# Graph layer and attention on one core: y transposed into the bank of the spread scales, O scaled and split by four heads, new orders on all engines

## What was changed

- `y_back` transposes both halves of y into `ps_r`, one after the other, instead of into the two banks of `ps_g`. The first half waits until ScalarE has copied the spread scales of the item before, the second until VectorE has formed the first half's residual. `spread_scales` in turn waits until the residuals of the next item's y are formed.
- VectorE's scaling of O, ScalarE's copy to its high part and GpSimd's subtraction for its low part are each done in four pieces of 128x256 per item instead of two of 128x512, and `project_o` waits for each piece.
- `last_qk` waits for the previous item's first result instead of the next item's first residual; `transpose_h2` waits for the previous item's results.
- All tables of places are new.

```diff
@@ -611,22 +611,24 @@
 
 FRAME = 100 * H
 FIRST = 400
-PE_AT = {"y0": -1187, "y1": -1083, "h0": -907, "h1": -881, "qk0a": -660, "qk0b": -595, "v0a": -554, "v0b": -461,
-    "v1a": -341, "v1b": -271, "qk1a": -204, "qk1b": -190, "qk2a": -167, "qk2b": 16, "qk3a": 518, "qk3b": 543, "p00":
-    1818, "p10": 1823, "p01": 1882, "p11": 1996, "S0": -284, "S1": 142, "S2": 501, "S3": 721, "PV0": 553, "PV1": 569,
-    "PV2": 1752, "PV3": 1771, "R0": 843, "R1": 1715}
-ACT_AT = {"n0": -1161, "n1": -925, "h0": -889, "h1": -824, "qk0": -570, "v0": -477, "v1": -320, "qk1": -296, "qk2":
-    -143, "qk3": 535, "W0": 1031, "W1": 1596, "O0": 1114, "O1": 1789}
-DVE_AT = {"x0": -1185, "x1": -1090, "m0": -1177, "m1": -1059, "h0": -843, "h1": -815, "qk0": -600, "v0": -524, "v1":
-    -380, "qk1": -327, "qk2": -229, "qk3": 626, "I0": 689, "I1": 1247, "O0": 1028, "O1": 1393, "r0": 1851, "r1": 2030}
-POOL_AT = {"n0": -1075, "n1": -1062, "v0": -671, "v1": 164, "O0": 853, "O1": 1765, "bias": 1560, "bn": 1561}
-SP_AT = {"load": 682, "store0": 1670, "store1": 2762}
-ACT_EXP = (-318, -232, -230, -106, 180, 232, 299, 366, 421, 434, 800, 837, 987, 1095, 1148, 1179)
-ACT_HIGH = (-270, -123, 247, 257, 289, 339, 401, 419, 509, 512, 901, 996, 1093, 1147, 1239, 1290)
-DVE_ADD = (-397, -333, -326, -325, -284, -206, -2, 245, 444, 501, 598, 602, 811, 883, 1055, 1065)
-DVE_ZERO = (-385, -289, -227, -204, -132, -8, 340, 515, 552, 690, 838, 876, 891, 910, 1189, 1200)
-POOL_SPLIT = (-2, 0, 297, 472, 480, 489, 510, 517, 606, 671, 740, 762, 801, 980, 1030, 1282)
-SP_TURN = (-159, -88, 25, 38, 122, 140, 181, 263, 351, 371, 411, 446, 629, 939, 1073, 1116)
+PE_AT = {"y0": -1132, "y1": -1122, "h0": -915, "h1": -904, "qk0a": -610, "qk0b": -559, "v0a": -558, "v0b": -477,
+    "v1a": -465, "v1b": -233, "qk1a": -137, "qk1b": -120, "qk2a": -107, "qk2b": -103, "qk3a": 469, "qk3b": 601, "p00":
+    1625, "p10": 1827, "p01": 1860, "p11": 1935, "S0": -290, "S1": -101, "S2": 135, "S3": 742, "PV0": 611, "PV1": 677,
+    "PV2": 1516, "PV3": 1550, "R0": 949, "R1": 1618}
+ACT_AT = {"n0": -925, "n1": -691, "h0": -639, "h1": -628, "qk0": -519, "v0": -421, "v1": -229, "qk1": -66, "qk2": 64,
+    "qk3": 627, "W0": 988, "W1": 1764, "O0": 1118, "O1": 1175, "O2": 1779, "O3": 1826}
+DVE_AT = {"x0": -1075, "x1": -969, "m0": -1042, "m1": -940, "h0": -792, "h1": -771, "qk0": -588, "v0": -516, "v1":
+    -362, "qk1": -328, "qk2": -170, "qk3": 688, "I0": 734, "I1": 1324, "O0": 891, "O1": 977, "O2": 1724, "O3": 1790,
+    "r0": 2034, "r1": 2164}
+POOL_AT = {"n0": -1110, "n1": -986, "v0": -631, "v1": -275, "O0": 785, "O1": 883, "O2": 1561, "O3": 1660, "bias":
+    1546, "bn": 1247}
+SP_AT = {"load": 479, "store0": 1801, "store1": 2153}
+ACT_EXP = (-258, -169, 46, 81, 123, 131, 283, 374, 577, 583, 609, 944, 1057, 1132, 1192, 1323)
+ACT_HIGH = (-82, -20, 79, 163, 212, 273, 385, 398, 592, 666, 784, 1035, 1066, 1133, 1297, 1364)
+DVE_ADD = (-468, -441, -431, -350, -245, -231, -97, -11, 307, 326, 498, 732, 835, 851, 1014, 1015)
+DVE_ZERO = (-371, -303, -275, -216, 185, 212, 298, 351, 711, 750, 936, 946, 958, 1069, 1101, 1137)
+POOL_SPLIT = (-194, -121, -91, -48, 98, 178, 265, 299, 426, 651, 683, 717, 720, 849, 1169, 1188)
+SP_TURN = (-583, -544, -417, -315, -306, 9, 43, 121, 167, 186, 190, 538, 541, 640, 721, 931)
 QK_BANK = (1, 0, 1, 0)
 H_BANK = (1, 0)
 
@@ -845,11 +847,9 @@
             wait_alone(pool, p_hi_act, g + 1)
             pool.tensor_tensor(prob16[:, h % 4, 1], prob[:, h % PROBS], prob16[:, h % 4, 0], ALU.subtract).then_inc(p_lo_ready, 1)
 
-        def ot_low(i, u, half):
-            n = 2 * (2 * i + u) + half
-            wait_alone(pool, ot_hi_ready, n + 1)
-            pool.tensor_tensor(ot[:, 1, 2 * half:2 * half + 2].rearrange("p k n -> p (k n)"), ot_raw[:, half],
-                               ot[:, 0, 2 * half:2 * half + 2].rearrange("p k n -> p (k n)").bitcast(F32),
+        def ot_low(i, u, c):
+            wait_alone(pool, ot_hi_ready, KT * (2 * i + u) + c + 1)
+            pool.tensor_tensor(ot[:, 1, c], ot_raw[:, c // 2, c % 2 * N:c % 2 * N + N], ot[:, 0, c].bitcast(F32),
                                ALU.subtract).then_inc(ot_lo_ready, 1)
 
         apply_bn(0, 0)
@@ -861,9 +861,9 @@
                     normaliser(i, u, t)
                 if at == POOL_AT[f"v{t}"]:
                     split_v(i, u, t)
-            for half in range(2):
-                if at == POOL_AT[f"O{half}"]:
-                    ot_low(i, u, half)
+            for c in range(KT):
+                if at == POOL_AT[f"O{c}"]:
+                    ot_low(i, u, c)
             for h in range(H):
                 if at == POOL_SPLIT[h]:
                     split_prob(i, u, h)
@@ -903,12 +903,11 @@
             act.wait_ge(scale_in_psum, n + 1)
             act.activation(ot_raw[:, half], ps_r[:], ACT.Copy).then_inc(scale_copied, 1)
 
-        def ot_high(i, u, half):
+        def ot_high(i, u, c):
             b = 2 * i + u
             wait_past(act, projected, NT * b)
-            act.wait_ge(ot_raw_ready, 2 * b + half + 1)
-            act.activation(ot[:, 0, 2 * half:2 * half + 2].rearrange("p k n -> p (k n)"), ot_raw[:, half],
-                           ACT.Copy).then_inc(ot_hi_ready, 1)
+            act.wait_ge(ot_raw_ready, KT * b + c + 1)
+            act.activation(ot[:, 0, c], ot_raw[:, c // 2, c % 2 * N:c % 2 * N + N], ACT.Copy).then_inc(ot_hi_ready, 1)
 
         def softmax_exp(i, u, h):
             g = H * (2 * i + u) + h
@@ -936,11 +935,11 @@
                     h2t_high(i, u, half)
                 if at == ACT_AT[f"W{half}"]:
                     copy_scale(i, u, half)
-                if at == ACT_AT[f"O{half}"]:
-                    ot_high(i, u, half)
             for t in range(KT):
                 if at == ACT_AT[f"qk{t}"]:
                     qk_high(i, u, t)
+                if at == ACT_AT[f"O{t}"]:
+                    ot_high(i, u, t)
             for h in range(H):
                 if at == ACT_EXP[h]:
                     softmax_exp(i, u, h)
@@ -957,10 +956,11 @@
         def residual_one(i, u, t):
             b = 2 * i + u
             n = NT * b + t
+            wait_past(dve, result_ready, n - 2 * NT + 1)
             if t == 0:
                 dve.wait_ge(landed[u], 32 * (i + 1))
             dve.wait_ge(y_in_psum, n + 1)
-            dve.scalar_tensor_tensor(out=x1[:, u, t], in0=ps_g[:, t], scalar=0.0, in1=x_in[:, t],
+            dve.scalar_tensor_tensor(out=x1[:, u, t], in0=ps_r[:], scalar=0.0, in1=x_in[:, t],
                                      op0=ALU.max, op1=ALU.add).then_inc(x1_ready, 1)
 
         def row_moments(i, u, t):
@@ -1020,18 +1020,19 @@
             dve.wait_ge(exp_ready, HH * (n + 1))
             dve.reciprocal(row_inv[:, half], row_sum[:, u, half]).then_inc(row_inv_ready, 1)
             dve.wait_ge(nonzero_ready, HH * (n + 1))
-            wait_past(dve, ot_lo_ready, n - 1)
+            wait_past(dve, ot_lo_ready, 2 * (n - 1))
             dve.wait_ge(row_inv_ready, n + 1)
             dve.scalar_tensor_tensor(out=ot_raw[:, half].rearrange("p (t h d) -> p t h d", t=NT, h=HH),
                                      in0=nonzero[:, u, half].unsqueeze(3).to_broadcast([P, NT, HH, HD]), scalar=0.0,
                                      in1=row_inv[:, half].unsqueeze(3).to_broadcast([P, NT, HH, HD]),
                                      op0=ALU.is_gt, op1=ALU.mult).then_inc(row_scale_ready, 1)
 
-        def ot_scaled(i, u, half):
-            n = 2 * (2 * i + u) + half
-            dve.wait_ge(scale_copied, n + 1)
-            dve.wait_ge(pv_in_psum, 2 * (n + 1))
-            dve.tensor_tensor(ot_raw[:, half], ps_o[:], ot_raw[:, half], ALU.mult).then_inc(ot_raw_ready, 1)
+        def ot_scaled(i, u, c):
+            b = 2 * i + u
+            cols = slice(c % 2 * N, c % 2 * N + N)
+            dve.wait_ge(scale_copied, 2 * b + c // 2 + 1)
+            dve.wait_ge(pv_in_psum, KT * b + 2 * (c // 2) + 2)
+            dve.tensor_tensor(ot_raw[:, c // 2, cols], ps_o[:, cols], ot_raw[:, c // 2, cols], ALU.mult).then_inc(ot_raw_ready, 1)
 
         def residual_two(i, u, t):
             wait_past(dve, stored[t], 16 * (2 * i + u))
@@ -1053,11 +1054,11 @@
                     h2t_low(i, u, half)
                 if at == DVE_AT[f"I{half}"]:
                     row_scales(i, u, half)
-                if at == DVE_AT[f"O{half}"]:
-                    ot_scaled(i, u, half)
             for t in range(KT):
                 if at == DVE_AT[f"qk{t}"]:
                     qk_low(i, u, t)
+                if at == DVE_AT[f"O{t}"]:
+                    ot_scaled(i, u, t)
             for h in range(H):
                 if at == DVE_ADD[h]:
                     add_bias(i, u, h)
@@ -1073,15 +1074,19 @@
     def _(pe):
         def y_back(i, u, t):
             b = 2 * i + u
-            pe.wait_ge(y_ready, b + 1)
-            wait_past(pe, result_ready, NT * (b - 2) + t + 1)
+            if t == 0:
+                pe.wait_ge(y_ready, b + 1)
```

(35 more changed lines are left out.)

## The program it belongs to

```python
h = jnp.maximum(_layernorm(x), 0.0)
# graph layer, E = 4 experts
top1 = jnp.argmax(h.mean(axis=1) @ router_w + router_b, axis=-1)
out = jnp.einsum('bnm,bmk->bnk', adj, jnp.einsum('bnh,bhk->bnk', h, expert_w[top1]))
y = (out - mean[top1]) * rsqrt(var[top1] + 1e-5) * gamma[top1] + beta[top1]   # mean, var by expert
x = x + relu(y)
h = jnp.maximum(_layernorm(x), 0.0)
# attention, 16 heads of 32
q, k, v = heads(h @ Wq.T), heads(h @ Wk.T), heads(h @ Wv.T)
a = jnp.einsum('bhnd,bhmd->bhnm', q, k) * 512 ** -0.5 + 2 * adj
p = softmax(where(any(a != 0, axis=-1), a, -inf))    # nan -> 0
o = jnp.einsum('bhnm,bhmd->bhnd', p, v)
x = x + merge(o) @ Wo.T
```

## Baseline

| | before |
|---|---|
| median of 3 runs | 1700.51 us |
| profiled execution: own time, span | 1697.39 us, 1695.6 us |
| TensorE matmul busy | 1506.8 us (89%) |
| VectorE busy | 1317.2 us (78%) |
| ScalarE busy | 1225.8 us (72%) |
| GpSimd busy | 1079.0 us (64%) |
| busy share of the 16 DMA engines, probabilities' queue included | 63.0% |

### Profiler output for the unedited kernel

The page is one execution under the profiler, slowest core; times in us unless marked ns, Lnnn a source line. Parts: engine busy times, 40 slices in busy tenths (PEclk is TensorE's granted clock), DMA queues, the critical chain, the costliest instruction groups (busy, mean ns, idle before and its releaser), DMA issues.

```text
span 1695.6 us, 53128 instructions
## 1 busy us (share of the span) xinstructions
PE 1506.8 (89%) x16642; PEld 1292.2 (76%) x16642; DVE 1317.2 (78%) x4145; ACT 1225.8 (72%) x3569; POOL 1079.0 (64%) x1259
## 2 busy tenths in 40 slices
PE   4999999956898899998999888999989999999885
PEld 3888888846777787887788777778778788787774
DVE  5555555555888888888888888888888888888884
ACT  4555555515787888888878788887788888888874
POOL 3333433324666777777777777777667777777764
PEclk9999999977999999999999999999999999999998
DMA  5444444324787667777767677776766777776765
GB/s 182 141 146 145 136 136 136 124 75 82 140 152 147 143 147 154 155 161 157 151 145 151 146 148 156 154 154 142 152 145 142 154 152 161 160 158 144 152 115 112
DMA packets 599202, 243.98 MB, mean 144 GB/s; under 512 B 545906, under 2 KB 562290, under 8 KB 599154
## 3 DMA queue, kind: packets, MB, share of 16 engines
q1 hardware_dynamic: 599154, 243.38, 63.0%
HBM read 75.52 MB, written 33.55 MB: 64 GB/s over the span
## 4 chain that ended last, share of the span: by engine, by line
PE 18%; POOL 18%; issue 14%; ACT 11%; SPq 8%; DMA 5%; DVE 3%; POOLq 1%; ACTq 0%; DVEq 0%
POOL prob L846 9%; SPq L773 7%; PE ps_g L1105 6%; ACT prob L918 5%; DMA pt<-prob 5%; PE ps_o L1156 5%; POOL ot L851 3%; ACT prob L926 2%; PE ps_g L1179 2%; POOL out_t L817 2%; PE ps_g L1123 2%; POOL v L835 2%; POOL bias L807 2%; PE ps_g L1092 1%; ACT h2t L890 1%
## 5 line engine op out<-in xcount | busy, mean ns | idle before, releaser
L846 POOL TENSOR_TENSOR prob<-prob 128x512 f16<-128x512 f32 x512 | 599.6, 1188 | 238.1 <-ACT prob L926 229.1
L918 ACT ACTIVATE prob<-a,least 128x256 f32<-128x256 f32 x1024 | 511.0, 505 | 79.2 <-POOL prob L846 55.1
L1006 DVE CUSTOM_DVE_ANT_0 a<-ps_s,bias 128x256 f32<-128x256 f32 x1024 | 377.6, 418 | 38.6 <-PE ps_s L1137 38.1
L1105 PE MATMUL ps_g<-h2t,attn_hi 128*128 128x256 f32 x2048 | 350.0, 295 | 0.6 <-DVE h2t L980 0.6
L926 ACT ACTIVATE prob<-prob 128x512 f16<-128x512 f32 x512 | 310.5, 624 | 48.3 <-DMA pt<-prob 48.3
L1014 DVE TENSOR_REDUCE nonzero<-a 128x2 f32<-128x512 f32 x512 | 334.6, 680 | 2.9 <-issue 1.8
L1105 PEld LDWEIGHTS ps_g<-h2t,attn_hi 128*128 128x128 f32 x2048 | 298.8, 200 | 3.8 <-DVE h2t L980 1.0
L1156 PE MATMUL ps_o<-pt,v 128*32 128x256 f16 x6144 | 188.0, 276 | 32.5 <-DMA pt<-prob 32.5
L1105 PE MATMUL ps_g<-h2t,attn_lo 128*128 128x256 f32 x1024 | 213.7, 292 | 0.0
L918 ACT ACTIVATION_READ_ACCUMULATOR prob<-a,least 128x1 f32 x1024 | 198.4, 194 | 2.6 <-issue 2.6
L1156 PEld LDWEIGHTS ps_o<-pt,v 128*32 128x32 bf16 x6144 | 158.8, 98 | 52.1 <-issue 39.7
(11 more groups left out here) (108 smaller groups left out, 2553.1 us busy)
## 6 DMA issues: line engine op xcount, KB each, us to landing
x_in<-in_x SPq DMA_DIRECT2D x32, 512.0 KB, 4.3
out_t_scratch<-out_t SPq DMA_DIRECT2D x32, 512.0 KB, 3.0
h<-in_x SPq DMA_DIRECT2D x32, 512.0 KB, 5.1
out_t<-out_t_scratch SPq DMA_DIRECT2D x32, 512.0 KB, 4.2
out<-result SPq DMA_DIRECT2D x64, 256.0 KB, 2.3
adj_t_in<-in_adj_t SPq DMA_DIRECT2D x32, 256.0 KB, 3.2
adj_in<-in_adj SPq DMA_DIRECT2D x32, 256.0 KB, 5.2
pt<-prob SPq DMA_TRANSPOSE x512, 3.2
```

The costliest lines, as they stand in the source:

```text
L846: pool.tensor_tensor(prob16[:, h % 4, 1], prob[:, h % PROBS], prob16[:, h % 4, 0], ALU.subtract).then_inc(p_lo_ready, 1)
L918: op = act.activation(prob[:, h % PROBS, t], a[:, h % AS, t], ACT.Exp, bias=least[:, h % AS, t:t + 1], scale=-1.0, accum_out=row_sum[:, u, ...
L1006: op = dve.tensor_tensor_reduce(a[:, h % AS, t], ps_s[:, h % QUAD, t], bias[:, u, t], -1.0, BIG, ALU.add, ALU.min, least[:, h % AS, t:t + 1])
L1105: op = pe.matmul(ps_g[:, QK_BANK[t], w * N:(w + 1) * N], (attn_hi, attn_lo)[s][:, w * KT + k, t * P:(t + 1) * P], h2t[:, m, k], start=((s, ...
```

## Measured

Faster: a run takes 4.8% less time than it did.

The kernel after takes 1619.17 us (median of 4 runs, 1618.9 to 1619.68), the kernel before 1702.1 us beside it; the ratio is 0.9515, interval 0.9503 to 0.9527. That is 82.9 us, or 2.6 us in each of the 32 items.

A forecast was written before the change was run, and what follows sets the result against it. TensorE was taken as the second phase's limit, busy 948.6 of 1040 us. Gains of 2.0, 0.9 and 1.5 us made at most 4.4 an item; a good half, 74 us in all, gave 1628 us, range 1580 to 1688.

The forecast's parts named there:

- the change takes the first wait away at its root: Before y's second transposes: moving y to ps_r and half a projection between them remove TensorE's wait, 2.0 us an item.
- O's wait shrinks: TensorE's 0.9 us an item for GpSimd's low half of O shrinks through halved operations and later spread of scales.
- The fixed cost of the split: Added fixed costs on three engines from splitting O's operations, called small beside the gain; no size given.
- the clock, 1.5 us an item: Last q and k projection, behind y's wait: 4.37 us at clock 0.66 would take 2.9 at full clock.
- the new wait: New waits set against the gain: VectorE's little room, less TensorE work ahead of h2, R1 close to O's products; unsized singly.
- its sum of 4.4: Most to be gained per item of 40 us: 2.0 first wait, 0.9 second, 1.5 clock; 140 us over 32 items.
- a cut of one half: Only a good half of the summed gain was counted on: 2.3 us per item, 74 us in all.
- The way to the other side that was named: TensorE waits about 2.5 us for h2, the clock falls there, about 1712 us; slower by over 0.5% had 0.06.

## Afterwards

### Why the prediction was right in its number and wrong in its cause

The forecast was 1628 us, faster, from 1580 to 1688; measured were 1619.17 us against 1702.1.

**The main cause is the new set of orders; it makes half the gain alone, and the new bank pays only with it.** With the new orders alone the kernel took 1656.06 us (ratio 0.9752), about 42 us less than before. On top of them y's new bank brings about 20 us (1656.06 to 1634.74) and O in quarters 18 to 19 us (to 1637.41), and both together give 1619.17 us. Under the old orders the new bank costs 42 us (1738.71 us, ratio 1.0238), and bank and quarters together 51 us (1747.15 us, ratio 1.0294). The quarters under the old orders and without the bank were not run.

**Wrong: "the change takes the first wait away at its root", by the bank.** The prediction read TensorE's 2.0 us wait before y's second transposes as time to be had by moving y to another bank. The wait did vanish, with the bank alone too, but there the wait for the transposed probabilities grew to 3.0 us an item, and TensorE stood idle 4.0 us an item against 3.6 before. The 2 us lay beside a second chain of nearly equal length, which runs past TensorE: over ScalarE, GpSimd's splits, SyncE's queue and the DMA to the second P times V of the next item. In the kernel before, the chain that ended last goes over y's wait in one item, and in the next it leaves TensorE at 1028.4 and comes back only at 1065.86 (start, us, what):

```profile
1027.80 0.60 PE ps_g L1092 x4
...
1044.32 1.03 POOL bias L807
...
1053.23 1.17 POOL prob L846
1054.49 1.24 SPq L773
...
1062.60 3.13 DMA pt<-prob
...
1065.86 1.49 PE ps_o L1156 x48
```

A measure of it is the stretch from the end of the fourth P times V to the start of the second of the next item. Its mean over 540 to 1560 us is 16.5 us before, 16.3 with the bank alone, 15.1 with the new orders alone, where the wait for the probabilities has left the list, and 14.0 in the kernel after. So with the new orders alone the second chain takes at most 15.1 us: it is the orders that shorten it, with the old bank too. In one item of the kernel after it is 1023.42 - 1009.34 = 14.1 us:

```profile
1006.54 2.80 PE L1159 MATMUL ps_o<-pt,v 128*32 128x256 f16 x96
...
1023.42 1.49 PE L1159 MATMUL ps_o<-pt,v 128*32 128x256 f16 x48 [1.52 <-DMA pt<-prob]
```

What in the orders shortened it can be seen in GpSimd's queue. With the bank alone, where the fourth P times V ends at 1028.95, all six splits of heads 2 to 7 stand behind the low half of O (the group of `ot`):

```profile
1031.83 1.28 POOL L851 TENSOR_TENSOR ot<-ot_raw,ot 128x512 fp32r<-128x512 f32 x1
1033.06 4.56 POOL L846 TENSOR_TENSOR prob<-prob 128x512 f16<-128x512 f32 x4
1038.43 2.45 POOL L846 TENSOR_TENSOR prob<-prob 128x512 f16<-128x512 f32 x2 [0.81 <-ACT prob L926]
```

In the kernel after (end at 1009.34) three splits are done or under way before that point, a fourth comes before O's quarters, and four remain:

```profile
1007.02 3.42 POOL L848 TENSOR_TENSOR prob<-prob 128x512 f16<-128x512 f32 x3
...
1011.40 1.17 POOL L848 TENSOR_TENSOR prob<-prob 128x512 f16<-128x512 f32 x1
1012.68 0.74 POOL L852 TENSOR_TENSOR ot<-ot_raw,ot 128x256 fp32r<-128x256 f32 x1
1013.60 0.75 POOL L852 TENSOR_TENSOR ot<-ot_raw,ot 128x256 fp32r<-128x256 f32 x1 [0.18 <-ACT ot L910]
1014.30 4.61 POOL L848 TENSOR_TENSOR prob<-prob 128x512 f16<-128x512 f32 x4
```

The split that the second P times V needs is done 1040.88 - 1028.95 = 11.9 us after the fourth P times V with the bank alone, and 1018.91 - 1009.34 = 9.6 us after it in the kernel after: 2.3 of the 2.6 us by which the stretch is shorter. That this order of splits and O is the effective part of the new tables is read from the two traces; no run moved these steps alone. What the runs show is that, with the bank alone, the doubling of adj on GpSimd (1.02 us) moved in between the fourth P times V and the second makes the kernel slower (1756.86 against 1738.71 us), that an earlier load of adj, which takes 24.2 us of waiting from GpSimd over the run, changes little (1732.88 us, intervals overlap), and that the tables can't be had in parts: TensorE's new order with the others' old ones took 1864.36 us, the reverse 1830.53 us. The Trainium skill, page "TensorE: Matmul & The Clock Gate", section "Architectural detail: the array is 16× 32×32, not 1× 128×128", calls ScalarE's and VectorE's queues strictly first in, first out. The trace with TensorE's old order and the others' new ones agrees: VectorE stands 4.31 us before an addition that starts at 1034.28, though the first half of y, which the residual further back in its queue takes, was transposed at 1033.07.

**Right: O's wait shrinks.** 22.9 us of wait for GpSimd's low part over 26 items are 0 in the kernel after. With O in halves again, bank and orders as changed, 0.84 us an item came back. Under the old orders the quarters took that wait from 17.5 to 5.2 us over 560 to 1500 us, and the kernel did not become faster. The fixed cost of the split was rightly called small: VectorE pays 2 x 416 ns for 686, ScalarE 2 x 415 for 629, GpSimd 2 x 741 for 1287.

**Mis-sized: the clock, 1.5 us an item.** The prediction took the one item in which the projection behind the wait ran at 0.66 of the clock for every item. That item's projection of q and k took 4.37 us. In forty-us windows over the kernel before, 12 of 26 show a clock of 0.96 and the others 1.00; TensorE's busy time fell by 0.7 us an item, from 36.5 to 35.8.

**Right in kind, wrong in place: the new wait.** The prediction took 2.1 us an item off its sum of 4.4 for new waits: for h2, for VectorE's load and for the closeness of the scales to O's products. In the kernel after, TensorE doesn't wait before h2's transposes, and 2.5 us in all before its projections. The gain was eaten by the wait for the probabilities, 16.8 / 26 = 0.65 us before and 34.1 / 965 x 37.3 = 1.3 us after. The sum as measured: 2.0 for y, 0.9 for O, 0.7 for the clock, less 0.7 for the probabilities and 0.1 for other waits, which is 2.8 us an item or 90 us in 32 items; measured 82.9. This sum only adds up TensorE's idle and busy time; it doesn't share the gain out among the three parts of the change. The forecast's 74 us came from a cut of one half that had no row behind it. That it lay near is luck: an oversized clock and a too large discount cancel.

**The way to the other side that was named** was a 2.5 us wait for h2 with a fallen clock behind it, about 1712 us. The kernel after shows neither. The kernel with the new bank alone did the like at another place: 3.0 us of wait an item for the probabilities, a clock of 0.56 in the 6.8 us behind it, and 1738.71 us.

### What to carry to other kernels

A wait is only worth its length if no other chain of the same length runs beside it: before taking it away, measure the stretch between two fixed points of successive iterations (here one P times V and the next) and ask what else fills it. Where every engine follows a fixed order, resources (a bank, finer pieces) and the order have to be changed together: the same bank that brings about 20 us under one set of tables costs 42 us under another. And a wait that is merely moved isn't neutral: gathered in one wait of 3.1 to 3.5 us an item, it left TensorE's clock low behind it in 20 of 23 items here.

### What the runs showed of the hardware

Longer single waits of TensorE went with a lower granted clock. In the kernel before, with single waits of up to 2.1 us, 12 of 26 windows show 0.96 and the others 1.00; in the kernel after, with one of 1.2 to 1.5 us in nearly every item, all 26 windows show 1.00. With the bank alone, and one of 3.1 to 3.5 us in each item, 20 of 23 windows of 41 us show 0.96 or less, and the 48 matmuls behind the wait took 2.4 to 2.8 us in 20 items, in place of 1.49. The length alone doesn't settle it: behind the waits of 3.12, 3.14 and 3.47 us the 48 matmuls took 1.49, and other waits of the same length were followed by a low clock. Behind the wait of 3.24 us that ended at 1004.20 the stretch up to the third P times V took 21.95 us in place of 20.5, so that this wait cost 4.7 us in all.

The same VectorE operation that forms the row scales, 128x512, took 984 ns in the mean before and 1263 ns after, without a change to it. With the bank alone it took 983 ns and with the new orders alone 1204, so it goes with the orders; which neighbour slows it isn't settled.
